# Edge pass of a graph network: counts of a group kept in one PSUM bank, ranks in one run, rows scattered by pair

### What does this kernel compute?

```python
act = jax.nn.softplus
i, j = (edge_index[0], edge_index[1])
x_i = x[i]
x_j = x[j]
out_i = act(jnp.concatenate([x_i, edge_attr], -1) @ W).reshape(-1, HEADS, DIM)
out_j = act(jnp.concatenate([x_j, edge_attr], -1) @ W).reshape(-1, HEADS, DIM)
alpha = act((jnp.concatenate([out_i, out_j], -1) * att).sum(-1))
```

### What was edited?

- TensorE now adds the counts of the eight tiles of a group into nine rows of 50 counts in one PSUM bank: a matmul with the identity puts the counts before the group into all nine rows, and tile j is added to rows j+1 to 8. ScalarE copies the nine rows once for each group.
- The ranks of the eight tiles follow in one run behind the first pair's outputs.
- TensorE turns the next group's gathered rows ahead of the last pair.
- VectorE takes places early in the group, and logits are written for each pair; GpSimd alternates two gathers and two scatters, and gathers run two groups ahead.
- The block of zeros that clears the count table is half as wide and written eight times instead of four.

```diff
--- before.py
+++ after.py
@@ -706,7 +706,7 @@
     soft = [e.sb(f"soft{p}", [P, 2, WIDE]) for p in TWO]
     prod = e.sb("prod", [P, 2, WIDE])
     dots = e.sb("dots", [P, G, 2 * HEADS])
-    upto = [e.sb(f"upto{q}", [P, NB]) for q in TWO]
+    upto = e.sb("upto", [P, G + 1, NB])
...
@@ -717,32 +717,33 @@
     z = [e.ps(f"z{p}", [P, 2, WIDE]) for p in TWO]
     at = e.ps("at", [P, 512])
     at_hi = at[:, 0:G * NB].rearrange("p (g b) -> p g b", b=NB)
-    nxt = e.ps("nxt", [P, 512])
+    counted = e.ps("counted", [P, 512])
+    runs = counted[:, 0:(G + 1) * NB].rearrange("p (g b) -> p g b", b=NB)
     att_ps = e.ps("att_ps", [P, 2, OUTJ])
-    ZERO = -(-NU * LD // (P * 8 * GROUPS))
+    ZERO = -(-NU * LD // (P * 16 * GROUPS))
     zero = e.sb("zero", [P, ZERO])
-    count_parts = net.count_d[0:8 * GROUPS * P * ZERO].rearrange("(n p k c) -> n p k c", p=P, k=4, c=ZERO)
-    assert 8 * GROUPS * P * ZERO <= NU * LD + EP
+    count_parts = net.count_d[0:16 * GROUPS * P * ZERO].rearrange("(n p k c) -> n p k c", p=P, k=8, c=ZERO)
+    assert 16 * GROUPS * P * ZERO <= NU * LD + EP
     zero_made, cleared = net.sem("edge_zero_made"), net.sem("edge_cleared")
...
@@ -779,40 +780,41 @@
                 for q in TWO:
                     load_group((it * 2 + q + 1) * G, 1 - q)
                     sp.dma_start(count_parts[bass.ds(it * 2 + q, 1), :, :, :].rearrange("n p k c -> (n p) k c"),
-                                 zero[:, None, :].to_broadcast([P, 4, ZERO])).then_inc(cleared, 16)
+                                 zero[:, None, :].to_broadcast([P, 8, ZERO])).then_inc(cleared, 16)
             sp.wait_ge(cleared, 16 * 2 * GROUPS)
 
         @block.gpsimd
...
+            pool.wait_ge(rows_cleared, 1)
+            for q in TWO:
+                pool.dma_start(net.spare_d[q], rows[q][:, 0, ROW - 1:ROW]).then_inc(scattered[q], 16)
+
+            def gather(q, tiles):
+                for j in tiles:
                     pool.indirect_dma_start(
                         out=gath[q][:, j * D:(j + 1) * D], out_offset=None, in_=net.h0_d,
                         in_offset=bass.IndirectOffsetOnAxis(ap=idx[q][:, j:j + 1], axis=0)
                     ).then_inc(gathered[q], 16)
 
-            def scatter(q):
+            def scatter(q, tiles):
                 pool.wait_ge(rows_ready, 1).then_inc(rows_ready, -1)
-                for j in range(G):
+                for j in tiles:
                     pool.indirect_dma_start(
                         out=net.rows_d, out_offset=bass.IndirectOffsetOnAxis(ap=place[q][:, j:j + 1], axis=0),
                         in_=rows[q][:, j, :], in_offset=None).then_inc(scattered[q], 16)
 
-            gather(0)
+            for q in TWO:
+                pool.wait_ge(idx_ready, 1).then_inc(idx_ready, -1)
+                gather(q, range(G))
             with Loop(nc, pool, GROUPS):
                 for q in TWO:
-                    gather(1 - q)
-                    scatter(1 - q)
-            scatter(1)
-            pool.wait_ge(scattered[0], 16 + 16 * G * GROUPS)
-            pool.wait_ge(scattered[1], 16 * G * (GROUPS + 1))
-            pool.wait_ge(gathered[0], 16 * G * (GROUPS + 1))
+                    pool.wait_ge(idx_ready, 1).then_inc(idx_ready, -1)
+                    for p in range(HALF):
+                        gather(q, (2 * p, 2 * p + 1))
+                        scatter(q, (2 * p, 2 * p + 1))
+            for q in TWO:
+                pool.wait_ge(scattered[q], 16 + 16 * G * GROUPS)
+                pool.wait_ge(gathered[q], 16 * G * (GROUPS + 1))
...
@@ -823,9 +825,9 @@
                 s.wait_ge(blocks_free, 1).then_inc(blocks_free, -1)
                 s.copy(item[q][:, 1, :], net.row_item[:, 1, bass.ds(w0, G)]).then_inc(blocks_listed, 1)
 
-            def save(j):
-                s.wait_ge(moved, 1).then_inc(moved, -1)
-                s.copy(upto[j % 2][:, 0:NBU], nxt[:, 0:NBU]).then_inc(saved, 1)
+            def save():
+                s.wait_ge(group_counted, 1).then_inc(group_counted, -1)
+                s.copy(upto[:, :, :], runs).then_inc(group_saved, 1)
...
-            def softplus_tail(soft, z, ready, j=None, last=None):
-                s.activation(soft, z, ACT.Exp).then_inc(exp_made, 1)
-                if j is not None:
-                    save(j)
-                if last is not None:
-                    save(last)
+            flat = lambda x: x[:, :, :].rearrange("p t f -> p (t f)")
+
+            def raise_z(p):
+                s.wait_ge(z_ready, 1).then_inc(z_ready, -1)
+                s.activation(flat(soft[p % 2]), flat(z[p % 2]), ACT.Exp).then_inc(exp_made, 1)
+
+            def log_soft(p):
                 s.wait_ge(exp_made, 1).then_inc(exp_made, -1)
-                s.activation(soft, soft, ACT.Ln, bias=1.0).then_inc(ready, 1)
-
-            flat = lambda x: x[:, :, :].rearrange("p t f -> p (t f)")
-
-            def tail(p, j=None, last=None):
-                s.wait_ge(z_ready, 1).then_inc(z_ready, -1)
-                if p == HALF - 1:
-                    s.sem_inc(feats_free, 1)
-                softplus_tail(flat(soft[p % 2]), flat(z[p % 2]), soft_ready, j, last)
-
+                s.activation(flat(soft[p % 2]), flat(soft[p % 2]), ACT.Ln, bias=1.0).then_inc(soft_ready, 1)
+
+            s.activation(upto[:, G, NBU:NB], net.part[:, :], ACT.Copy, bias=float(EP)).then_inc(exp_made, 1)
+            s.wait_ge(exp_made, 1).then_inc(exp_made, -1)
+            s.copy(upto[:, G, 0:NBU], net.first[:, :]).then_inc(group_saved, 1)
             ids(0, 0)
             ids(G, 1)
-            for k in TWO:
-                s.activation(upto[k][:, NBU:NB], net.part[:, :], ACT.Copy, bias=float(EP))
             turn(0)
+            save()
             with Loop(nc, s, GROUPS) as it:
                 for q in TWO:
-                    save(0)
-                    tail(0, 1, 2)
+                    raise_z(0)
                     ids((it * 2 + q + 2) * G, q)
-                    save(3)
-                    tail(1, 4)
-                    save(5)
-                    tail(2, 6, 7)
+                    log_soft(0)
+                    raise_z(1)
+                    log_soft(1)
+                    raise_z(2)
+                    log_soft(2)
                     turn(1 - q)
-                    tail(3)
+                    raise_z(3)
+                    s.sem_inc(feats_free, 1)
+                    save()
+                    log_soft(3)
 
...
-            def running(q, j):
-                if j == 0:
-                    pe.wait_ge(src_onehots, 1).then_inc(src_onehots, -1)
-                    pe.wait_ge(at_free, 1).then_inc(at_free, -1)
-                pe.matmul(at_hi[:, j, :], earlier[q][:, j, :], many[:, :], start=True, stop=False,
-                          skip_group_check=True)
-                pe.wait_ge(saved, 1).then_inc(saved, -1)
-                ins = pe.matmul(at_hi[:, j, :], oh_loT[q][:, j * P:(j + 1) * P], upto[j % 2][:, :],
-                                start=False, stop=True, skip_group_check=True)
-                if j == G - 1:
-                    ins.then_inc(at_ready, 1)
-                pe.matmul(nxt[:, 0:NBU], oh_lo[q][:, :, j], oh_hi[q][:, 0:NBU, j], start=False, stop=False,
-                          skip_group_check=True).then_inc(moved, 1)
-
-            pe.matmul(nxt[:, 0:NBU], net.ident[:, :], net.first[:, :], start=True, stop=False,
-                      skip_group_check=True).then_inc(moved, 1)
+            def ranks(q):
+                pe.wait_ge(src_onehots, 1).then_inc(src_onehots, -1)
+                pe.wait_ge(at_free, 1).then_inc(at_free, -1)
+                pe.wait_ge(group_saved, 1)
+                for j in range(G):
+                    pe.matmul(at_hi[:, j, :], earlier[q][:, j, :], many[:, :], start=True, stop=False,
+                              skip_group_check=True)
+                    ins = pe.matmul(at_hi[:, j, :], oh_loT[q][:, j * P:(j + 1) * P], upto[:, j, :],
+                                    start=False, stop=True, skip_group_check=True)
+                ins.then_inc(at_ready, 1)
+
+            def count_group(q):
+                pe.wait_ge(count_onehots, 1).then_inc(count_onehots, -1)
+                pe.wait_ge(group_saved, 1).then_inc(group_saved, -1)
+                pe.matmul(runs, net.ident[:, :], upto[:, G:G + 1, :].to_broadcast([P, G + 1, NB]), start=True,
+                          stop=False, skip_group_check=True)
+                for j in range(G):
+                    ins = pe.matmul(runs[:, j + 1:G + 1, 0:NBU], oh_lo[q][:, :, j],
+                                    oh_hi[q][:, 0:NBU, j].unsqueeze(1).to_broadcast([P, G - j, NBU]), start=False,
+                                    stop=j == G - 1, skip_group_check=True)
+                ins.then_inc(group_counted, 1)
+
             pe.sem_inc(at_free, 1)
             pe.sem_inc(z_free, 2)
             pe.wait_ge(half_cleared, 1)
             pe.sem_inc(blocks_free, 2)
             pe.wait_ge(weights_loaded, 16 * 4)
```

(90 more changed lines are left out.)

### Where does the old version spend its time?

One profiled execution on the slowest core, in us unless ns is written; L12 is line 12 of the kernel. 1 busy time (PEld: TensorE's weight loads), 2 busy tenths in 40 slices (PEclk: granted clock), 3 DMA queues, 4 the chain that ended last, 5 costly groups with the idle time before them and its releaser, 6 DMA issues. The chain is left out here.

```text
span 16844.7 us, 144853 instructions
## 1 busy us (share of the span) xinstructions
PE 7746.1 (46%) x29057; PEld 5174.8 (31%) x29057; DVE 6577.8 (39%) x9549; ACT 2655.4 (16%) x5059; POOL 8123.4 (48%) x8196
## 2 busy tenths in 40 slices
PE   4555555555555555400000355873333353333368
PEld 3333333333333333200000254233333333333333
DVE  5566656666666656461111598021111121111112
ACT  0233333333333333210000011010000010000000
POOL 0445455555555545367676301016666636666620
PEclk9677777777777777655555565985555565555579
DMA  1344433333333333611111365751111131111146
GB/s 22 92 105 106 105 105 106 105 105 105 106 111 106 104 100 105 88 11 33 30 26 29 105 195 166 262 211 23 23 23 23 23 108 23 23 23 23 23 150 237
DMA packets 1037248, 1461.82 MB, mean 87 GB/s; under 512 B 518430, under 2 KB 733950, under 8 KB 1011953
## 3 DMA queue, kind: packets, MB, share of 16 engines
q1 hardware_dynamic: 652002, 1075.95, 21.9%
q0 software_dynamic: 284800, 382.51, 8.9%
q10 hardware_dynamic: 100368, 2.41, 0.7%
HBM read 946.06 MB, written 512.36 MB: 87 GB/s over the span
## 5 line engine op out<-in xcount | busy, mean ns | idle before, releaser
L1576 POOL DMA_INDIRECT l2s_got<-rel_d,l2s_idx x3232 | 3078.0, 952 | 2507.6 <-POOLq L1573 992.9
L1603 PE MATMUL l2s_ps<-l2s_got,l2s_oh 128*128 128x65 f32 (+1 forms) x6464 | 1658.8, 424 | 3001.9 <-issue 1656.8
L803 POOL DMA_INDIRECT rows_d<-edge_rows,edge_place x1624 | 1725.8, 1063 | 2721.1 <-POOLq L801 2243.6
L883 PE MATMUL edge_z<-edge_w,edge_feats 128*128 128x512 f32 x3232 | 2128.5, 747 | 1013.5 <-PEq L880 670.0
L1603 PEld LDWEIGHTS l2s_ps<-l2s_got,l2s_oh 128*128 128x128 f32 x6464 | 1466.6, 324 | 3194.9 <-issue 3193.6
L1628 DVE TENSOR_TENSOR l2s_oh<-l2s_iota,all_dloc 128x1024 f32<-128x1024 f32 x404 | 485.1, 1222 | 4180.8 <-DVEq L1633 2117.0
L1284 POOL DMA_INDIRECT count_d<-counts_list_val,counts_list_idx x1568 | 1654.2, 1055 | 634.7 <-issue 488.6
L795 POOL DMA_INDIRECT edge_gath<-h_d,edge_idx x1624 | 1591.6, 980 | 532.1 <-issue 499.9
L1388 PE MATMUL at_ps<-at_msg,at_oh 128*128 128x128 f32 x3520 | 751.8, 400 | 2227.4 <-issue 1082.1
L898 PE MATMUL edge_at<-edge_upto,edge_oh_loT 128*128 128x50 f32 x3232 | 713.1, 306 | 1806.9 <-issue 898.6
L971 DVE SCALAR_TENSOR_TENSOR edge_rows<-edge_soft,edge_z 128x512 f32<-128x512 f32 x808 | 551.6, 683 | 2522.4 <-DVEq L968 1639.0
(11 more groups left out here) (389 smaller groups left out, 9988.4 us busy)
## 6 DMA issues: line engine op xcount, KB each, us to landing
at_rows<-rows_d SPq DMA_DIRECT2D x444, 528.0 KB
count_d<-edge_zero SPq DMA_DIRECT2D x202, 994.0 KB
l1s_cnt<-count_d SPq DMA_DIRECT2D x49, 1600.0 KB, 6.5
ch_cnt<-count_d SPq DMA_DIRECT2D x49, 1600.0 KB, 6.4
rel_d<-l2t_out SPq DMA_DIRECT2D x100, 768.0 KB, 3.2
l1s_cnt<-count_d SPq DMA_DIRECT2D x49, 1536.0 KB, 6.1
ch_cnt<-count_d SPq DMA_DIRECT2D x49, 1536.0 KB, 6.1
edge_drow<-loc_d SPq DMA_DIRECT2D x203, 256.0 KB
```

What stands on the lines that cost most here:

```text
L803: pool.indirect_dma_start(out=net.rows_d, out_offset=bass.IndirectOffsetOnAxis(ap=place[q][:, j:j + 1], axis=0), in_=rows[q][:, j, :], in_ ...
L883: pe.matmul(z[p % 2][:, t, :], feats[q][:, j * P:(j + 1) * P], w[:, :], start=True, stop=False, skip_group_check=True)
L1576: pool.indirect_dma_start(out=got[r][:, j, 0:cols], out_offset=None, in_=table, in_offset=bass.IndirectOffsetOnAxis(ap=idx[i][:, k:k + 1], ...
L1603: ins = pe.matmul(ps_flat[:, bass.ds(blocks[j], wide)], oh[q][:, j, :], got[r][:, j, 0:wide], start=False, stop=True, skip_group_check=True)
```

### How fast was the old version?

| | |
|---|---|
| time, median of 3 runs | 13079.41 us (13068.62 to 13083.76) |
| span of the profiled execution | 16844.7 us |
| TensorE matmuls busy | 7746.1 us (46%) |
| VectorE busy | 6577.8 us (39%) |
| ScalarE busy | 2655.4 us (16%) |
| GpSimd busy | 8123.4 us (48%) |
| DMA mean | 87 GB/s |

### Faster or slower?

The edit cost 2.1% of the run time.

The changed kernel takes 13,348.3 us (median of 4 runs, 13,331.7 to 13,361.6) against 13,074.0 us: a ratio of 1.0206, 95% interval 1.0194 to 1.0218. It is 274 us slower.

What follows compares the result with a forecast made beforehand. It took the TensorE, ScalarE, VectorE chain per pair of tiles, with ScalarE's count copies inside, for the bound. A gain of 2.1 us x 202 groups = 430 us from 13,074 gave 12,650 us, range 12,250 to 13,010.

Steps and rivals of the forecast that it cites:

- What bounds the stage: Edge pass: TensorE, ScalarE, VectorE chain per pair bounds it, ScalarE's copies inside; 23 to 25 us a group, floor 21.1.
- the forecast gain: Edge pass: a little over half of 2 to 4 us above the floor goes, 2.1 us x 202 groups = 430 us.
- The floors: Edge pass, work a group: about 21.1 us on GpSimd and about 20.1 us on VectorE.
- What it adds on VectorE: Edge pass, VectorE's work: the prediction listed no added work there, size nothing.
- Scatters by pair: Edge pass, GpSimd: scatters by pair leave its work as it is, about 21.1 us a group, and fill its wait.
- What the change removes: ScalarE in the edge pass: seven of eight running-count copies, 0.198 us each, about 1.4 us a group, and eight round trips.
- the round trips: Edge pass: eight times a Logarithm stood behind a copy that stood behind a matmul; all removed, no separate size.
- The count: Edge pass: adds a 450-column copy, an f32 identity matmul (about 1.3 us) and 1,372 bf16 columns (at most 2.0 us).
- The way to the other side: Edge pass: last logarithm waits for the group's count, VectorE waits 1.5 us more than it saves; 13,380 us; slower 0.10.

### Why was the prediction wrong?

The main cause of the measured slowdown: the change gave VectorE, 90% full already, 1.5 us more to do or to wait for behind its own results in every group of 22.2 us, and it put the last gathers of a group behind scatters that wait for VectorE. Undoing two new orders (GpSimd's gathers all ahead of its scatters, ScalarE's last logarithm ahead of the copy of the counts) gave 149 of the 274 us back. Undoing also VectorE's logits by pair of tiles, with one scatter of eight, gave another 102 us. About 22 us stay. Logits by pair alone, put into the kernel before, cost 121 us: that is the largest single cost shown. Of the 102 us it isn't shown how much is VectorE's and how much the single scatter's.

Figures for the kernel before are taken here from a profile whose span equals its time (13,070.8 us; it differs in a narrower block of zeros alone, which cost nothing: 13,063.3 against 13,065.7 us).

- *What bounds the stage.* The prediction took the chain TensorE, ScalarE, VectorE with its copies for the bound, from a profiled execution stretched to 16,844.7 us. It estimated 23 to 25 us a group without the stretch, so 2 to 4 us above GpSimd's 21.1 us, of which 2.1 us would go. This step failed, and with it the forecast gain. The stage takes 22.2 us a group, and GpSimd works 21.3 us of it; 0.9 us times 202 groups, about 180 us, was all there was to win at these durations, not 430. That alone gives a smaller gain and no loss. The floors themselves were read nearly rightly from the stretched trace: 21.1 us for GpSimd and 20.1 us for VectorE (its rows give 20.0), measured 21.3 and 19.9.
- *What it adds on VectorE.* This is the first of two steps that turned the gain into a loss: the prediction put it at nothing. Measured are 1.5 us a group more: 0.7 us of busy time, of which three more small instructions of 0.16 us are 0.5, and 0.8 us of waits on a result just ahead, in front of the logits, the products and the dot products.
- *Scatters by pair.* The second such step: they were to leave GpSimd's work as it is and fill its wait. Its work grew from 21.3 to 21.6 us a group, its wait for rows from 0.9 to 1.6 us, and the last gathers now stand behind scatters that wait for the third pair's logits; TensorE waited 3.1 us a group for them. With the gathers ahead of the scatters and nothing else changed, the kernel took 13,280.6 us, 59 us less; with the last logarithm early as well, 161 us less than with that alone.
- *What the change removes.* ScalarE's copies did shrink (one of 0.54 us for eight of 0.20), and the round trips went. VectorE's wait for logarithms fell by 0.6 us a group, not 2.1, and not all of that need be the copies': it fell by 0.2 us too where VectorE's logits alone were split.
- *The count.* The f32 identity matmul was put at 1.3 us and the 1,372 more bf16 columns at 2.0 us at most. In one group of the changed kernel, read from its timeline, the identity takes 0.95 us and the eight matmuls together 3.33 us, for eight of 0.25 us before, so 1.3 us more. These terms were not too small. What failed is the place: the whole count stands in front of the last logarithm. With that logarithm ahead of the copy and nothing else changed the kernel took 13,351.7 us, so alone it explains nothing; with the late gathers gone as well it is worth 90 us (13,280.6 to 13,190.6).
- *The way to the other side.* The prediction named 13,380 us, 32 us from the measured time, through VectorE waiting 1.5 us more than it saves. The size was near by luck: VectorE's waits for ScalarE fell, and it is its own time that rose by 1.5 us. The order that it named, the last logarithm behind the count, is worth 90 us at most and not 300.
- *The clock* is no part of it: the mean granted clock in the stretch is 0.93 of full speed after and 0.88 before.

### What carries over to other kernels?

Add up work plus issue time of every engine in the stage and set it against the stage's period, in a profile whose span equals the measured time. What a change can win ends at the fullest engine, here 0.9 us of 22.2. That engine's work is no constant: a gather that started beside a bf16 tensor_tensor of VectorE took 1.41 us, one beside a reduction 0.99, and GpSimd's busy time moved between 16.1 and 17.0 us a group over these kernels. Before splitting a hand-over into parts, look at what stands behind each part in the receiving queue: a gather behind a scatter that waits for the end of a group lands late for the next one. Small instructions and waits on the result just ahead are dear on an engine that is 90% full: three more of 0.16 us a group, with the waits that came with them, cost 121 us of 13,062.

### What did the runs show of the hardware?

- VectorE waiting on its own last result. In the kernel before, in its profile as long as its time, another instruction of VectorE stands between each product and its dot product, and no idle time. With the two next to each other, the dot product starts 0.82 us after a product of 0.68 us that otherwise hands over after 0.60 us (4013.81 to 4014.63 in the changed kernel), 0.22 us more; a copy and then the logits that wait for it leave 0.22 us idle. The Trainium skill, page "VectorE: DVE Perf Modes", section "The DRAIN you can't avoid", says of eight copies that a semaphore after each costs nothing extra. In this kernel a wait on the operation directly ahead does cost these 0.2 us, and the measurement decides.
- bf16 columns read 16 bytes apart. By shape, the count's matmul takes 860 ns with 392 columns and 268 ns with 49, or 1.73 ns a column; each of the two parts of an f32 matmul of line 883 takes 0.43 us from start to start for 512 contiguous columns (4022.42 to 4023.28 us for both), 0.84 ns a column. So these bf16 columns are twice as dear as those of one f32 part. The page "SBUF — State Buffer" of the Trainium skill, section "Door 1: The DMA port swizzle", states that SBUF has 16-byte lines and wants at least two hits in each; the one-hots' columns lie eight bf16 values, one such line, apart, which agrees. No run here lays them out otherwise.
- GpSimd's DMA instructions beside VectorE's bf16 work. A gather takes 998 ns on average in the kernel before, 1,094 ns after, and 953 ns where the kernel before writes its logits by pair. Which instruction of VectorE runs when it starts tells most of it. After, from 2,000 to 3,500 us, the gathers that start beside the bf16 tensor_tensor of line 962 take 1.41 us, those beside a reduction or beside nothing 0.99 and 0.98 us; single ones reach 1.64 us (4004.59 us). The f32 products of line 984 read their second input from PSUM, and the seven gathers beside them take 0.96 us. That the two hold each other up was not isolated.
